# Moving the pair products of a dot-interaction tower: predicated copies over plain copies, against plain copies and a packing transfer

### What does this kernel compute?

```python
e = jnp.stack([tbl_0[ids[:, 0]], tbl_1[ids[:, 1]],
...
], axis=1)                                       # [512, 32, 128], float32
dot = jnp.einsum('bnd,bmd->bnm', e, e)
iu, ju = jnp.triu_indices(32, k=1)
z = dot[:, iu, ju]                               # [512, 496]
h = jnp.concatenate([z, dense_ctx], axis=1)      # [512, 512]
h = jnp.maximum(h @ W_top1 + b_top1, 0.0)        # W_top1 is 512 x 512
h = jnp.maximum(h @ W_top2 + b_top2, 0.0)        # W_top2 is 512 x 256
y = h @ W_top3                                   # [512, 1]
```

### Which lines change?

The rows of `pairs` hold, for k in 0 to 15, two features in one quadrant: for each partner j either the product of k with j or that of k + 16 with j. ScalarE copies the half k + 16 of all quadrants (16 copies of 32 x 64 for a block), and VectorE then writes the half k over it where the mask `behind` says so (16 predicated copies of 32 x 64 for a block), each tile of four after ScalarE's same tile. Layer one has 4 chunks of 128 rows and one of the 16 dense rows; the packing DMA goes. The transposes of block 1 go into the look-ups, those of all later blocks one step ahead of before. The last unit's layer one is done in two halves of 64 samples, 5 chunks by 4 output tiles each, the first half beside the moves of the last block.

```diff
-HALF = QUAD // 2
-COL_CHUNKS = FEATS // NQ
-STAGED = 2
-CHUNKS = COL_CHUNKS - STAGED
-SOON_CHUNKS = range(CHUNKS - STAGED)
-LATE_CHUNKS = range(CHUNKS - STAGED, CHUNKS)
+HALF = FEATS // 2
+CHUNKS = HALF // NQ
 
 WARM_UP = 11
 
 
-EARLY = {3: (0,), 4: (1,), 5: (2,)}
-N_EARLY = 3
+EARLY = {3: (0,), 4: (1,), 5: (2,), 6: (3, 4, 5)}
+N_EARLY = 6
...
-        pairs = sb("pairs", [P, COL_CHUNKS, n_batch])
+        pairs = sb("pairs", [P, CHUNKS, n_batch])
+        behind_sb = sb("behind_sb", [P, CHUNKS], I32)
+        dense_sb = sb("dense_sb", [n_dense, n_batch])
+        w1_dense_sb = sb("w1_dense_sb", [n_dense, n_h1])
...
-            sp.wait_ge(dense_in, 16)
-            for v in range(units):
-                samples = slice(v * UNIT, (v + 1) * UNIT)
-                for q in range(NQ):
-                    sp.wait_ge(pairs_low, (2 * v + 1) * NQ + (q + 1))
-                    sp.wait_ge(pairs_high, (2 * v + 1) * NQ + (q + 1))
-                    sp.dma_start(pairs[q * QUAD:q * QUAD + HALF, CHUNKS - STAGED:CHUNKS, samples],
-                                 pairs[q * QUAD + HALF:(q + 1) * QUAD, CHUNKS:COL_CHUNKS, samples]
-                                 ).then_inc(packed, 16)
+            sp.dma_start(w1_dense_sb[:], w1_dense).then_inc(weights_in, 16)
+            sp.dma_start(dense_sb[:], dense).then_inc(dense_in, 16)
+            sp.dma_start(behind_sb[:], behind).then_inc(behind_in, 16)
...
-        def move_pairs(copy, tiles, u, done):
-
-            for q in range(NQ):
-                for s in tiles:
-                    c1 = COL_CHUNKS - 1 if q == NQ - 1 else COL_CHUNKS
-                    src = gram[u % 2][s * QUAD:(s + 1) * QUAD, :, :].rearrange("p g (c q) -> p c g q", q=NQ)
-                    dst = pairs[q * QUAD:(q + 1) * QUAD, 0:c1, u * BLOCK:(u + 1) * BLOCK]
-                    dst = dst.rearrange("p c (s g) -> p c s g", s=NQ)
-                    last = copy(dst[:, :, s, :], src[:, 0:c1, :, q])
-                last.then_inc(done, 1)
+        def rows_and_places(u, s, q, first):
+
+
+            src = gram[u % 2][s * QUAD:(s + 1) * QUAD, :, first:first + HALF].rearrange("p g (c q) -> p c g q", q=NQ)
+            dst = pairs[q * QUAD:(q + 1) * QUAD, :, u * BLOCK:(u + 1) * BLOCK]
+            return src[:, :, :, q], dst.rearrange("p c (s g) -> p c s g", s=NQ)[:, :, s, :]
...
+            def choose(u):
+
+                for s in range(NQ):
+
+                    dve.wait_ge(tile_moved, u * NQ + s + 1)
+                    for q in range(NQ):
+                        src, dst = rows_and_places(u, s, q, 0)
+                        mask = behind_sb[q * QUAD:(q + 1) * QUAD, :].rearrange("p (c o) -> p c o", o=1)
+                        last = nc.vector.copy_predicated(dst, mask.broadcast_to([QUAD, CHUNKS, GROUPS]), src)
+                last.then_inc(pairs_ready, 1)
...
-            copy_sets(1)
-            for u in range(last_block - 2):
-                move(u)
-                copy_sets(u + 2)
-            move(last_block - 2)
-            move(last_block - 1)
-            copy_sets(last_block)
-            move(last_block)
+            dve.wait_ge(behind_in, 16)
+            copy_sets(2)
+            choose(0)
+            choose(1)
+            copy_sets(3)
+            choose(2)
+            copy_sets(4)
+            choose(3)
+            copy_sets(5)
+            choose(4)
+            copy_sets(6)
+            choose(5)
+            choose(6)
+            copy_sets(7)
+            choose(7)
...
             def move(u):
+
                 act.wait_ge(gram_ready, u + 1)
-                move_pairs(nc.scalar.copy, range(NQ // 2), u, pairs_low)
+                for s in range(NQ):
+                    for q in range(NQ):
+                        src, dst = rows_and_places(u, s, q, HALF)
+                        last = nc.scalar.copy(dst, src)
+                    last.then_inc(tile_moved, 1)
...
-            copy_sets(sets_of(1))
+            copy_sets(sets_of(2))
             move(0)
-            copy_sets(sets_of(2))
             move(1)
             copy_sets(sets_of(3))
             move(2)
             hidden1(0)
-            for v in range(1, last_unit):
-                copy_sets(sets_of(2 * v + 2))
-                move(2 * v + 1)
-                hidden2(v - 1)
-                if v < last_unit - 1:
-                    copy_sets(sets_of(2 * v + 3))
-                move(2 * v + 2)
-                result(v - 1)
-                hidden1(v)
-            copy_sets(sets_of(last_block))
-            move(last_block)
-            hidden2(last_unit - 1)
-            result(last_unit - 1)
+            copy_sets(sets_of(4))
+            move(3)
+            hidden2(0)
+            copy_sets(sets_of(5))
+            move(4)
+            result(0)
+            hidden1(1)
+            copy_sets(sets_of(6))
+            move(5)
+            hidden2(1)
+            move(6)
+            result(1)
+            copy_sets(sets_of(7))
+            hidden1(2)
+            move(7)
+            hidden2(2)
+            result(2)
...
-                    pe.wait_ge(pairs_low, (u - 1) * NQ)
-                    pe.wait_ge(pairs_high, (u - 1) * NQ)
+                    pe.wait_ge(pairs_ready, u - 1)
...
+            def layer1_product(m, c, samples, sums, start):
+                if c < CHUNKS:
+                    return nc.tensor.matmul(sums, w1_sb[:, c, m * P:(m + 1) * P], pairs[:, c, samples], start=start,
+                                            stop=False, skip_group_check=True)
+                return nc.tensor.matmul(sums, w1_dense_sb[:, m * P:(m + 1) * P], dense_sb[:, samples], start=start,
+                                        stop=True, skip_group_check=True)
+
+            def layer1(v):
                 pe.wait_ge(weights_in, 16 * n_weights)
-                pe.wait_ge(pairs_low, (2 * v + 2) * NQ)
-                pe.wait_ge(pairs_high, (2 * v + 2) * NQ)
-                banks = 1 if tile_done is None else M1
-
-                def product(m, c):
-
-                    return nc.tensor.matmul(sums[m], w1_sb[:, c, m * P:(m + 1) * P],
-                                            pairs[:, c, v * UNIT:(v + 1) * UNIT],
-                                            start=(c == 0 and m < banks), stop=(c == CHUNKS - 1),
-                                            skip_group_check=True)
-
+                pe.wait_ge(dense_in, 16)
+                pe.wait_ge(pairs_ready, 2 * v + 2)
                 for m in range(M1):
-                    for c in SOON_CHUNKS:
-                        product(m, c)
-                pe.wait_ge(packed, (v + 1) * (16 * NQ))
-                for m in range(M1):
-                    for c in LATE_CHUNKS:
-                        last = product(m, c)
-                    if tile_done is not None:
-                        last.then_inc(tile_done, 1)
-                if tile_done is None:
-                    last.then_inc(h1_done, 1)
+                    for c in range(CHUNKS + 1):
+
+                        last = layer1_product(m, c, slice(v * UNIT, (v + 1) * UNIT), unit_h1_ps[m], m == 0 and c == 0)
+                last.then_inc(h1_done, 1)
+
+            def last_layer1(half, tiles):
+
+                pe.wait_ge(pairs_ready, last_unit * 2 + half + 1)
+                first = half * BLOCK
+                for m in tiles:
+                    for c in range(CHUNKS + 1):
+                        last = layer1_product(m, c, slice(last_unit * UNIT + first, last_unit * UNIT + first + BLOCK),
+                                              last_h1_ps[m][:, first:first + BLOCK], c == 0)
+                    if half == 1:
+                        last.then_inc(last_h1_done, 1)
...
-            transpose_block(1)
+            transpose_block(2)
             pe.wait_ge(duo_placed, DUOS - 1)
             pe.wait_ge(last_placed, 1)
             gram_block(0)
-            transpose_block(2)
             gram_block(1)
             transpose_block(3)
             gram_block(2)
-            layer1(0, unit_h1_ps)
-            for v in range(1, last_unit):
-                transpose_block(2 * v + 2)
-                gram_block(2 * v + 1)
-                layer2(v - 1)
-                if v < last_unit - 1:
-                    transpose_block(2 * v + 3)
-                gram_block(2 * v + 2)
-                layer3(v - 1)
-                layer1(v, unit_h1_ps)
-            transpose_block(last_block)
-            gram_block(last_block)
-            layer2(last_unit - 1)
-            layer3(last_unit - 1)
-            layer1(last_unit, last_h1_ps, tile_done=last_h1_done)
+            layer1(0)
+            transpose_block(4)
+            gram_block(3)
+            layer2(0)
+            transpose_block(5)
+            gram_block(4)
+            layer3(0)
+            layer1(1)
+            transpose_block(6)
+            gram_block(5)
+            layer2(1)
+            gram_block(6)
+            layer3(1)
+            layer1(2)
+            transpose_block(7)
+            last_layer1(0, range(1))
```

(74 more changed lines are left out.)

### What did one profiled run look like?

The page is one execution under the profiler, slowest core; times in us unless marked ns, Lnnn a source line. Parts: engine busy times, 40 slices in busy tenths (PEclk is TensorE's granted clock), DMA queues, the critical chain, the costliest instruction groups (busy, mean ns, idle before and its releaser), DMA issues.

```text
span 124.3 us, 3788 instructions
## 1 busy us (share of the span) xinstructions
PE 114.2 (92%) x1614; PEld 96.7 (78%) x1614; DVE 81.6 (66%) x152; ACT 74.9 (60%) x140; POOL 77.2 (62%) x78
## 2 busy tenths in 40 slices
PE   5939998999999999999999889999999989977993
PEld 5927856778888888888878669988898869875991
DVE  0176979999999979977646999368604733253001
ACT  4074995695978979796424956367606833355041
POOL 2788888878788878887887878787878750000000
PEclk9995999999999999999999999999999999999999
DMA  3999976895979692589411222122212230000000
GB/s 65 269 385 392 309 215 253 236 364 177 374 174 337 195 314 103 123 332 366 122 54 50 67 59 73 49 67 65 69 42 67 54 79 5 0 5 21 0 5 1
DMA packets 7394, 18.45 MB, mean 148 GB/s; under 512 B 2113, under 2 KB 3265, under 8 KB 7250
## 3 DMA queue, kind: packets, MB, share of 16 engines
q1 hardware_dynamic: 4754, 13.45, 31.6%
q0 software_dynamic: 2304, 4.72, 13.8%
q10 hardware_dynamic: 320, 0.04, 0.2%
HBM read 17.94 MB, written 0.00 MB: 144 GB/s over the span
## 4 chain that ended last, share of the span: by engine, by line
PE 81%; ACT 5%; DVE 5%; DMA 4%; issue 2%; SPq 1%; DVEq 0%; ACTq 0%
PE hidden_ps L491 22%; PE gram_ps L491 20%; PE hidden_ps L540 14%; PE gram_ps L529 11%; PE turned L474 5%; PE turned L540 4%; DMA whole<-hot_tables_dram 4%; PE hidden_ps L564 3%; DVE pairs L284 2%; ACT pairs L284 2%; ACT h L410 1%; PE gram_ps L605 1%; DVE one_hot L299 1%; PE hidden_ps L571 1%; DVE low L307 1%
## 5 line engine op out<-in xcount | busy, mean ns | idle before, releaser
L260 POOL DMA_INDIRECT rows<-table_dram,row_idx x72 | 76.6, 1063 | 23.5 <-issue 20.7
L299 DVE TENSOR_SCALAR one_hot<-hot_id,numbers_sb 128x1024 fp32r<-128x1024 int32 (+1 forms) x56 | 35.8, 691 | 6.1 <-DMA hot_id<-hot_ids_dram 2.7
L284 DVE COPY pairs<-gram_ps 32x128 f32<-32x128 f32 (+1 forms) x64 | 18.3, 287 | 9.1 <-PE gram_ps L529 7.9
L284 ACT COPY pairs<-gram_ps 32x128 f32<-32x128 f32 (+1 forms) x64 | 16.1, 252 | 10.9 <-PE gram_ps L529 9.9
L358 ACT CAST high<-whole 128x1024 fp32r<-128x1024 f32 x14 | 14.2, 1049 | 13.2 <-DMA whole<-hot_tables_dram 6.2
L307 DVE TENSOR_TENSOR low<-whole,high 128x1024 fp32r<-128x1024 f32 x14 | 16.9, 1217 | 2.2 <-ACT high L358 2.2
L491 PE MATMUL hidden_ps<-one_hot,high 128*128 128x512 f32 x49 | 16.1, 408 | 1.9 <-ACT high L358 1.9
L540 PE MATMUL hidden_ps<-pairs,w_sb 128*128 128x128 f32 x144 | 17.1, 278 | 0.4 <-issue 0.3
L540 PEld LDWEIGHTS hidden_ps<-pairs,w_sb 128*128 128x128 f32 x144 | 16.4, 192 | 1.1 <-issue 1.1
L273 DVE COPY emb_t<-turned 128x384 f32<-128x384 f32 x14 | 10.6, 831 | 10.1 <-PE turned L474 10.0
L529 PE MATMUL gram_ps<-emb_t 128*32 128x32 f32 x1024 | 14.8, 199 | 2.3 <-ACT emb_t L273 0.9
(11 more groups left out here) (40 smaller groups left out, 98.6 us busy)
## 6 DMA issues: line engine op xcount, KB each, us to landing
whole<-hot_tables_dram SPq DMA_DIRECT2D x14, 512.0 KB, 5.5
hot_id<-hot_ids_dram SPq DMA_DIRECT2D x6, 512.0 KB, 4.6
w_sb<-w_dram SPq DMA_DIRECT2D x1, 1536.0 KB, 9.0
rows<-table_dram,row_idx POOLq DMA_INDIRECT x72, 3.7
hot_id<-hot_ids_dram SPq DMA_DIRECT2D x2, 256.0 KB, 4.7
w_sb<-w_dram SPq DMA_DIRECT2D x1, 512.0 KB, 10.6
pairs<-pairs SPq DMA_DIRECT2D x16, 16.0 KB
ids_firsts_sb<-ids_firsts_dram SPq DMA_DIRECT2D x1, 72.0 KB, 2.0
```

The lines of the kernel that those rows point to most:

```text
L260: pool.indirect_dma_start(rows[:, place * GATHERS + k, :], None, table, bass.IndirectOffsetOnAxis(row_idx[:, u * GATHERS + k:u * GATHERS + ...
L284: last = copy(dst[:, :, s, :], src[:, 0:c1, :, q])
L299: nc.vector.tensor_scalar(one_hot[k % ONE_HOTS][:].rearrange("p t s -> p (t s)")[:, 0:n], hot_id[j % 2][:, 0:n], numbers_sb[:, c:c + 1], N ...
```

### What were the times without the change?

| | |
|---|---|
| time, median of 3 | 125.87 us (125.71 to 126.56) |
| profiled execution: its own time | 126.13 us |
| profiled execution: its span | 124.3 us |
| TensorE matmul busy | 114.2 us, 92% |
| VectorE busy | 81.6 us, 66% |
| ScalarE busy | 74.9 us, 60% |
| granted TensorE clock, mean | 0.986 |
| chain that ended last | PE 81%, ACT 5%, DVE 5%, DMA 4% |

### Did it help?

Change in run time: +12.7%.

The changed kernel takes 142.06 us (median of 4, 141.31 to 145.27); the kernel before took 125.79 us in the same comparison. The ratio is 1.127, 95% interval 1.116 to 1.138: 13% slower, and far outside the range of 124.9 to 129.2.

The account below looks back on a forecast made before the run. Behind the look-ups the kernel was taken as bound by TensorE in program order. The terms -2.8 - 0.3 + 1.7 + 2.0 and about 0.8 gave +1.4, so 127.2 us, range 124.9 to 129.2.

Parts of the forecast that it names:

- Layer one falls from 24 products to 20: Layer one, units 0 to 2: 48 instructions at 0.116 us become fewer, saving 0.92 us a unit, together 2.8 us.
- the 9.3 counted: Last unit's layer one: 40 matmuls of 64 samples, 80 instructions, take 9.3 us in place of 5.55.
- has nothing to fill that with: Start: TensorE waits while VectorE finishes blocks 0 and 1, some 8.7 us; unit 0 ends about 2 us later.
- The moves: Copies for the blocks: 233 ns each on VectorE, 3.9 us a block; ScalarE's 16 about 3.3 us; later moves hidden.
- The step stays when the samples halve: Last unit's layer one: instructions of 64 samples still step at 0.116 us, because weight loads last as long.
- The strongest case for a faster kernel: 64-sample matmuls step at about half of 0.116 us, giving back 3.4 us: 123.8 us; faster by over 1% got 0.18.
- The cost of halves: Tail: 3.7 us more in the last unit, about 2 us of it in idle time, so about 1.7 us longer.
- 0.3 us for the packing: The packing goes; it held TensorE for only some 0.3 us, counted as a saving.
- 0.8 us for transposes and small waits: Transposes brought forward and small waits on TensorE add about 0.8 us.

### Why was the prediction wrong?

The forecast was slower by 1.4 us, 127.2 us; the time was 142.06 us. The direction was right, the size was not, and the 15 us in between come from two causes it did not have. The main cause is the product of the 16 dense rows behind each output tile's four products of 128 rows: it costs time at every change of row count, and TensorE's clock stays low while such products run among the others. With nothing changed but those rows padded to 128, the kernel took 129.32 us (1.018 of before, where the changed kernel was at 1.127); with them left at 16 and only placed together behind the unit's other products, 130.68 us (1.033).

- **Layer one falls from 24 products to 20, at an unchanged 0.116 us an instruction, saving 0.92 us in each of three units.** This is the step that failed first. A unit, 40 instructions, took 6.0 us at full clock, not 4.63: the ten instructions of an output tile took 1.50 us. With the four 16-row products of a unit placed together, its 40 instructions took 4.85 us, so a change between 128 and 16 rows costs 0.19 us; with the rows padded, ten instructions took 1.12 us, near the 1.16 forecast. The saving of 2.8 us was in truth a loss of 3 x 0.46 = 1.4 us. The last unit does layer one in two halves of 64 samples, and at full clock its eight half tiles come to 8 x 1.39 = 11.1 us in place of the 9.3 counted. Together 6 us of the miss. The forecast counted the dense product as one more of the same kind.
- **The clock stays at its full level.** This was never said but stood behind every term. The forecast itself had TensorE waiting at the start (it "has nothing to fill that with") and priced the wait alone. From 68 to 77 us TensorE was busy 4.54 us of 9 (before 8.14), and from 78 to 92 us the clock was 1.2 GHz. With 12 matmuls of the identity put into the wait it was busy 7.34 of the 9, the clock of the profiled execution stayed at 2.4 GHz there, and the time was 137.5 us (1.081 of before). A second low stretch, from 129.5 to 136.4 us, came after 8 us in which 64-sample products of 128 rows and of 16 rows took turns, with TensorE shown busy throughout. It was absent with the last unit's layer one done whole, with padded rows and with the 16-row products placed together. The two stretches cost about 5.7 and 3.1 us, the larger part of the miss; with the 6 us above that is 14.8 of 14.9.
- **Idle time alone does not explain the first stretch.** With padded rows the idle time was as long (4.73 us busy of 9) and the clock fell likewise, but it was back by 82 us; with a 16-row product behind each tile it came back at 92, 5 us after the last of them had ended. With these products placed together it was back at 81 us, before the first of them ran. What holds the clock down, whether the gaps at each change, the few rows at work or the mix with what follows, was not separated. Nor was it for the second stretch, where layer one done whole changes both the number of samples and the time for which the two row counts take turns (6 us in place of 8).
- **The moves.** Right: 224 ns a predicated copy against 233 forecast, 3.8 us a block on VectorE against 3.9, ScalarE 3.5 us against 3.3. Unit 0's layer one started at 77.2 us. In the one profile with padded rows in which the clock stayed full up to there, it ended at 81.8 us, 2.2 us later than before; the forecast was about 2.
- **The step stays when the samples halve.** Right: 1.12 us for ten instructions of 64 samples as of 128, with padded rows. The strongest case for a faster kernel, half the step, did not occur. The cost of halves, forecast 1.7 us, was about 1.1.
- **The sum, without the two missing causes.** With the 12 filling matmuls and padded rows the kernel took 127.73 us, 1.007 of before; the forecast's 127.2 was 1.011. That the rest of the sum came out so close is in part luck: 0.3 us for the packing and 0.8 us for transposes and small waits were not measured by themselves. With the last unit's layer one whole besides, the kernel took 126.80 us, the same as before: the new scheme of moves, with its costs taken away, gains nothing either.

The page "TensorE: Matmul & The Clock Gate" of the Trainium skill says, in its section on LDWEIGHTS, that a weight load goes by columns and not by rows. The single loads of this trace are near that (182 ns for 16 rows, 191 for 128), and the forecast priced the dense product in the same way; what the loads' own durations do not show is the 0.19 us at each change. The same page, Part 1, tells that activity releases the clock's throttle. The fall at 78 us, after a stretch half idle, fits that. What followed does not show it: the clock stayed low from 79 to 91 us with matmuls shown busy for 12.00 of 12 us, and it fell again at 129.5 us after 11.00 of 11. The measurement decides here: a full busy share in the profile did not tell what the clock would do.

### What carries over to other kernels?

Before a remainder of a contraction gets matmuls of its own with fewer rows, compare padding it to the full row count, or put all such products one after the other: here that one choice was 12 to 14 us of 142. When a change adds a wait on TensorE, price it twice, as the wait and as the clock that may fall behind it, and look at what kind of work follows the wait, since here that decided whether the clock was back after 3.5 us or after 14. Read the granted clock by stretches before comparing any busy times.

### What did the runs show of the hardware?

- A change between products of 128 rows and of 16 rows cost 0.19 us at 2.4 GHz (a unit of 40 instructions took 6.01 us with eight changes, 4.85 with two), though the weight loads show as 191 and 182 ns.
- fp32 products with 128 weight columns stepped at 0.112 us an instruction with 128 samples and with 64.
- The clock fell to 1.2 GHz at 129.5 us, after TensorE's matmuls had shown as busy for 11.00 of 11 us (64-sample products of 128 rows with 16-row ones between them from 121 us on). It did not with 128 rows throughout, with the 16-row products placed together, or with the last unit's layer one whole, which was also shorter (6 us in place of 8).
- An idle time of 2.23 us near the end was followed by a clock of 1.2 GHz in one profile (115.2 to 118.6 us, padded rows and filler) and by the full clock in another (16 rows, no filler), both with the last unit's layer one whole.
- A predicated copy of 32 x 64 from PSUM over SBUF took 224 ns on VectorE, 9 ns less than plain copies of more columns had suggested.
